# Head scatters by tile, expert results kept in SBUF, exponentials moved, and compares that read PSUM

## The diff under test

- Each head scatter waits for its own tile of the projection, not for all; table2 is stored in five parts.
- The results of groups 5 and 6 (of 0 to 6) stay in SBUF in XN, whose columns of X2T earlier groups have used up; they are neither stored nor loaded. ORDER begins with group 5. The two diagonal matrices of the combine move.
- The Exps of the last three pieces stand between the experts of group 5, that of the last piece no longer behind group 6; the pieces 4 and 5 have other bounds. The last piece's sums are stored by SyncE.
- The first matmul of the carry between partitions runs behind the experts of group 0, not ahead of them.
- The table of numbers `which`, that the compares of `pick`, `choose` and `counted` read, lies in a PSUM bank in place of SBUF. It keeps its type (f16).

```diff
@@ -42,8 +42,9 @@
 PASS_AT, PREFIX_AT, COLUMNS_AT, STEPS = (None, 0, 200), 10, 32, 160
 COUNT_AT = PASS_AT[2] + COLUMNS_AT + STEPS + 4
 BUNCH = 8
-PIECES = ((0, 48), (48, 96), (96, 144), (144, 192), (192, 208), (208, 240), (240, 256))
-ORDER = (2, 3, 4, 0, 1, 5, 6)
+PIECES = ((0, 48), (48, 96), (96, 144), (144, 192), (192, 224), (224, 240), (240, 256))
+ORDER = (5, 2, 3, 4, 0, 1, 6)
+KEPT = GROUPS - 1
 SHARES = 48 * GROUPS
 BIG = 1.0e30
 ROUND = 12582912.0
@@ -205,7 +206,7 @@
         jrow = cut(RR, 5600, CH // 2)
         W1s = cut(RR, 0, KT, FF)
         bunches = [cut(RR, 6912 + 512 * i, 512).bitcast(F16).rearrange("p (k c) -> p k c", c=BUNCH) for i in range(5)]
-        which, of_edge, of_chunk = bunches[0], bunches[1:3], bunches[3:5]
+        numbers, of_edge, of_chunk = bunches[0], bunches[1:3], bunches[3:5]
         place16 = cut(RR, 9472, C2 // 2).bitcast(F16)
         lo16 = cut(RR, 9616, CH // 2).bitcast(F16)
         HID = [cut(RR, 2048 + 4096 * b, FM, 512) for b in range(2)]
@@ -267,7 +268,7 @@
         RS = sb("RS", [P, 2048])
         REC = cut(RS, 0, CH + 16, 4)
 
-        diag = [cut(xn_flat, NE * 4 * D + 8 * P * b, 2, 4 * P).rearrange("p e (t n) -> p e t n", t=4) for b in range(2)]
+        diag = [cut(xn_flat, NP + 512 * (GROUPS - 1) + 2 * P * b, 2, P) for b in range(2)]
         gT = [RS[0:NE, 512 * b:512 * b + 512] for b in range(2)]
         M2 = cut(RS, 0, P)
         MADD = cut(RS, P, P)
@@ -298,9 +299,17 @@
         y_of = lambda region, start, tiles: region[:, start:start + NE * tiles * D].rearrange(
             "p (e t d) -> p e t d", e=NE, t=tiles)
         Y = [y_of(RR, 1600, 4), y_of(RR, 1600 + NE * 4 * D, 4), y_of(RQ, 0, 4), y_of(RQ, NE * 4 * D, 4),
-             y_of(xn_flat, 0, 4), y_of(RT, 0, 4), y_of(RT, NE * 4 * D, 1)]
+             y_of(RT, 0, 4)]
+
+        def results(g, e):
+
+            if g < KEPT:
+                return Y[g][:, e, :, :]
+            at, tiles = (0, 4) if g < GROUPS else (512 * (GROUPS - 2), 1)
+            return cut(xn_flat, at + NP * (e // 2) + tiles * D * (e % 2), tiles, D)
 
         B = [ctx.enter_context(nc.psum_tensor(f"bank{i}", [P, 512], F32)) for i in range(8)]
+        which = B[4][:, :].bitcast(F16).rearrange("p (k c) -> p k c", c=BUNCH)
 
         table1 = nc.dram_tensor("table1", [NP, D], F32, kind="Internal").ap()
         recs = nc.dram_tensor("recs", [P * CH, 4], F32, kind="Internal").ap()
...
@@ -370,9 +379,8 @@
                                 A["L0_gnn_weight"][:, 64 * PARTS[r][c]:64 * PARTS[r][c] + 64]))
 
         def load_y(eng, g):
-            tiles = 4 if g < GROUPS else 1
             for e in range(NE):
-                eng.dma_start(Y[g][:, e, :, :], y_dram[e, g * 512:g * 512 + tiles * P, :].rearrange(
+                eng.dma_start(results(g, e), y_dram[e, g * 512:(g + 1) * 512, :].rearrange(
                     "(t p) d -> p t d", p=P)).then_inc(y_in[g], 16)
 
         block = ctx.enter_context(nc.Block())
@@ -425,8 +433,10 @@
             sp.wait_ge(seg_added, 4 + CH // 2)
             sp.dma_start(EW1, A["L0_ffn_W1"].rearrange("e (k p) n -> p e k n", p=P)).then_inc(experts_in, 16)
             sp.dma_start(EW2, A["L0_ffn_W2"].rearrange("e (k p) n -> p e k n", p=P)).then_inc(experts_in, 16)
-            sp.wait_ge(tab2_ready, 1)
-            sp.dma_start(table2.rearrange("(t p) f -> p t f", p=P), HT).then_inc(tab2_out, 16)
+            for n in range(PARTS_N):
+                sp.wait_ge(h_out, 2 + PART * n + PART)
+                sp.dma_start(table2.rearrange("(t p) f -> p t f", p=P)[:, PART * n:PART * n + PART, :],
+                             HT[:, PART * n:PART * n + PART, :]).then_inc(tab2_out, 16)
 
 
             def store_y(g):
@@ -438,22 +448,23 @@
             store_y(0)
             sp.wait_ge(begin_out, 16 * T)
             sp.dma_start(begin, firsts[0:P * C2, :].rearrange("(p c) f -> p c f", p=P)).then_inc(begin_in, 16)
-            with sp.Fori(1, GROUPS) as g:
+            with sp.Fori(1, KEPT) as g:
                 store_y(g)
-            for e in range(NE):
-                sp.wait_ge(eo_out, 2 + 8 * GROUPS + e + 1)
-                sp.dma_start(y_dram[e, (T - 1) * P:NP, :], y_ring[e][:, 0:D]).then_inc(y_out[e], 16)
+
+            last = len(PIECES) - 1
+            sp.wait_ge(sums_ready, last + 1)
+            sp.dma_start(sums2.rearrange("(p c) f -> p c f", p=P)[:, PIECES[last][0]:C2, :], G[:, PIECES[last][0]:C2, :]).then_inc(sums_out, 16)
 
             for s in range(4):
-                sp.wait_ge(y_out[s], 16 + 16 * (2 * GROUPS + 1))
+                sp.wait_ge(y_out[s], 16 + 16 * 2 * KEPT)
+            sp.wait_ge(eo_out, 2 + 8 * GROUPS + NE)
             for g in (2, 3, 4):
                 load_y(sp, g)
             sp.wait_ge(sums_out, 16 * len(PIECES))
             load_y(sp, 0)
             sp.wait_ge(corr_out, 16)
             sp.dma_start(carried, corr[0:NP, :].rearrange("(t p) f -> p t f", p=P)).then_inc(corr_in, 16)
-            for g in (1, 5, 6):
-                load_y(sp, g)
+            load_y(sp, 1)
 
             for i, g in enumerate(ORDER):
                 sp.wait_ge(combined, i + 1)
@@ -530,10 +541,10 @@
 
 
             gp.wait_ge(begins_ready, 1)
-            gp.wait_ge(tab2_ready, 1)
             for t in range(T):
+                gp.wait_ge(h_out, 2 + t + 1)
                 gp.indirect_dma_start(firsts, at_index(begini, t), HT[:, t, GH:2 * GH], None).then_inc(begin_out, 16)
-            gp.wait_ge(tab2_out, 16)
+            gp.wait_ge(tab2_out, 16 * PARTS_N)
             gp.wait_ge(idx2_ready, 1)
             gp.indirect_dma_start(head, None, table2, at_index(headi, 0)).then_inc(head_in, 16)
             for c in range(C2):
@@ -688,17 +699,21 @@
                     n, place, b = (2 * e + h, (2 * e + h) % 4, h) if tiles == 4 else (e, e, e % 2)
                     width = 2 * D if tiles == 4 else D
                     act.wait_ge(eo_done, 4 + 8 * g + n + 1)
-                    act.wait_ge(y_out[place], 16 + 32 * g + (16 * (e // 2) if tiles == 4 else 0))
-                    act.activation(y_ring[place][:, 0:width], B[4 + b][:, 0:width], ACT.Copy).then_inc(eo_out, 1)
-
-            def moe(g, tiles, between=None):
+                    if g < KEPT:
+                        act.wait_ge(y_out[place], 16 + 32 * g + 16 * (e // 2))
+                        keep = y_ring[place][:, 0:width]
+                    else:
+                        keep = results(g, e)[:, 2 * h:2 * h + width // D, :].rearrange("p t d -> p (t d)")
+                    act.activation(keep, B[4 + b][:, 0:width], ACT.Copy).then_inc(eo_out, 1)
+
+            def moe(g, tiles, between={}):
                 gelus(g, 0, tiles)
                 for e in range(NE):
                     if e + 1 < NE:
                         gelus(g, e + 1, tiles)
                     emit(g, e, tiles)
-                    if between and e == 1:
-                        between()
+                    if e in between:
+                        piece(between[e])
             def piece_out(k):
                 first, last = PIECES[k]
                 act.wait_ge(sums_ready, k + 1)
@@ -714,11 +729,8 @@
             for g in range(1, GROUPS - 1):
                 moe(g, 4)
                 piece(g - 1)
-            moe(GROUPS - 1, 4, lambda: piece(GROUPS - 2))
-            piece(GROUPS - 1)
+            moe(GROUPS - 1, 4, {1: 4, 2: 5, 3: 6})
             moe(GROUPS, 1)
-            piece(GROUPS)
-            piece_out(GROUPS)
             act.wait_ge(carry_go, 4)
             act.activation(weight, weight, ACT.Exp, scale=-1.0).then_inc(esc_done, 1)
             for merge in range(2):
...
@@ -941,10 +953,8 @@
 
 
 
-            pe.wait_ge(carry_go, 1)
-            mm(B[6][:, 0:2 * P], ones[:, :], DG[:, 0:2, :].rearrange("p a b -> p (a b)"), start=True, stop=True).then_inc(carry_done, 1)
-
             pe.wait_ge(experts_in, 32)
+            pe.wait_ge(h_out, 2 + T)
 
             def first(g, e, tiles):
                 n = P * tiles
@@ -972,7 +982,10 @@
                     if e + 1 < NE:
                         first(g, e + 1, tiles)
                     second(g, e, tiles)
-            for g in range(GROUPS):
+            moe(0, 4)
+            pe.wait_ge(carry_go, 1)
+            mm(B[6][:, 0:2 * P], ones[:, :], DG[:, 0:2, :].rearrange("p a b -> p (a b)"), start=True, stop=True).then_inc(carry_done, 1)
+            for g in range(1, GROUPS):
                 moe(g, 4)
             moe(GROUPS, 1)
             pe.wait_ge(carry_go, 2)
@@ -1003,14 +1016,17 @@
                 pe.wait_ge(gt_out, i + 1)
                 if i >= 2:
                     pe.wait_ge(gb_added, i - 1)
-                pe.wait_ge(y_in[g], 16 * NE)
+                if g < KEPT:
+                    pe.wait_ge(y_in[g], 16 * NE)
+                else:
+                    pe.wait_ge(eo_out, 2 + 8 * GROUPS + NE)
                 for j in range(4 if g < GROUPS else 1):
                     o = B[2 + 2 * (i % 2) + j // 2][:, D * (j % 2):D * (j % 2) + D]
```

(23 more changed lines are left out.)

## The program it belongs to

```python
xn = _layernorm(x, axis=-1)
x = x + gnn(xn, src, dst, edge_weight, ...) + mix(xn[None], ...)[0]
x = x + ffn(_layernorm(x, axis=-1)[None], ..., edge_index)[0]

def gnn(x, edge_row, edge_col, edge_weight, weight, gamma, beta):   # 50,000 edges
    support = x @ _hamilton(weight)
    msgs = edge_weight[:, None] * support[edge_col]
    agg = jax.ops.segment_sum(msgs, edge_row, num_segments=n)
    ...
    return jnp.tanh(y)

def ffn(x, W_gat, att_src, att_dst, ..., W1, b1, W2, b2, edge_index):
    h = (x_flat @ W_gat).reshape(M, HEADS, NUM_EXPERTS)
    loops = jnp.arange(M, dtype=edge_index.dtype)
    src = jnp.concatenate([edge_index[0], loops])      # 32,768 edges and a loop per node
    dst = jnp.concatenate([edge_index[1], loops])
    a_src = (h * att_src).sum(-1)
    a_dst = (h * att_dst).sum(-1)
    e = jax.nn.leaky_relu(a_src[src] + a_dst[dst], negative_slope=0.2)
    e_max = jax.ops.segment_max(e, dst, num_segments=M)
    ee = jnp.exp(e - e_max[dst])
    denom = jax.ops.segment_sum(ee, dst, num_segments=M)
    alpha = ee / (denom[dst] + 1e-16)
    msg = h[src] * alpha[:, :, None]
    agg = jax.ops.segment_sum(msg, dst, num_segments=M).reshape(M, HEADS * NUM_EXPERTS) + b_gat
    scores = _layernorm(agg, ln_gamma, ln_beta).reshape(M, HEADS, NUM_EXPERTS).mean(1)
    ...
    topk_s, topk_i = jax.lax.top_k(scores, TOP_K)      # 2 of 4 experts
    w = jax.nn.softmax(topk_s, axis=-1)
    for ei in range(NUM_EXPERTS):
        g = jnp.where(topk_i == ei, w, 0.0).sum(-1)
        hh = jax.nn.gelu(x @ W1[ei] + b1[ei], approximate=False)
        out = out + g[..., None] * (hh @ W2[ei] + b2[ei])
    return out
```

## Where the time went without the edit

| what | value |
|---|---|
| time, median of 3 (lowest to highest) | 1749.91 us (1745.77 to 1753.31) |
| the profiled execution's own time / its span | 1754.78 us / 1753.1 us |
| busy share: TensorE, VectorE, ScalarE, GpSimd | 73%, 65%, 29%, 66% |
| span by the chain of waits: PE, POOL, DVE, issue, DMA | 35%, 22%, 17%, 11%, 9% |
| segment stage, 720 to 780 us: busy PE, DVE, ACT, POOL | 47.3, 55.0, 24.3, 46.0 us of 60 |
| compares against the table of numbers, 640 to 1190 us (L1367, L1375, L1399) | 47, 60 and 32 of 128x1024 f16, 680 to 690 ns each |
| experts, 1290 to 1560 us: PE busy | 265.6 us of 270 |
| 1560 to 1607 us: PE busy | 39.8 us of 47 |
| last expert matmul ends (chain of waits) | 1625.2 us |
| combine, 1700 to 1753 us: DVE busy | 43.5 us of 53 |

### One profiled run, no edit

How to read it: one execution, slowest core, us unless ns; L and a number is a source line. 1 busy time by engine, 2 the same in 40 slices (tenths; PEclk the granted TensorE clock), 3 DMA queues, 4 the chain that set the end, 5 groups by cost and what they waited for, 6 DMA issues and landing times.

```text
span 1753.1 us, 19265 instructions
## 1 busy us (share of the span) xinstructions
PE 1280.1 (73%) x4677; PEld 785.4 (45%) x4677; DVE 1133.4 (65%) x3532; ACT 507.5 (29%) x986; POOL 1155.3 (66%) x1166
## 2 busy tenths in 40 slices
PE   0008891999996677777777777882999999997228
PEld 0006640555555344443344444652766666666113
DVE  7985539899886789998789998758400121122358
ACT  0004320222221433433443433313423333334010
POOL 2777777777777677777777777730277777777400
PEclk9999955999998589999689999556599999999555
DMA  5001300000000333333333333380012222122742
GB/s 152 8 2 38 96 2 2 2 2 3 2 2 2 104 97 100 101 100 97 101 103 102 99 101 100 94 140 7 8 43 58 46 59 72 37 63 63 224 110 74
DMA packets 103123, 114.57 MB, mean 65 GB/s; under 512 B 41815, under 2 KB 86389, under 8 KB 103029
## 3 DMA queue, kind: packets, MB, share of 16 engines
q0 software_dynamic: 43520, 62.08, 15.9%
q1 hardware_dynamic: 49436, 46.84, 8.3%
q10 hardware_dynamic: 10072, 4.58, 1.0%
HBM read 87.76 MB, written 25.65 MB: 65 GB/s over the span
## 4 chain that ended last, share of the span: by engine, by line
PE 35%; POOL 22%; DVE 17%; issue 11%; DMA 9%; ACT 4%; DVEq 1%; POOLq 0%; ACTq 0%; SPq 0%
POOL RR L543 13%; PE bank L898 10%; DMA RT<-table,POSI 7%; PE bank L870 5%; PE bank L860 5%; POOL RT L529 5%; PE bank L879 4%; ACT RT L643 3%; DVE X L1731 2%; PE bank L838 2%; PE bank L802 2%; POOL firsts L535 1%; PE bank L800 1%; POOL RR L552 1%; DVE RR L1061 1%
## 5 line engine op out<-in xcount | busy, mean ns | idle before, releaser
L529 POOL DMA_INDIRECT RT<-table,POSI x440 | 449.6, 1022 | 140.6 <-PE bank L898 68.9
L519 POOL DMA_INDIRECT recs<-RS,POSI x392 | 397.6, 1014 | 160.4 <-issue 123.3
L898 PE MATMUL bank<-RT 128*128 128x256 f32 x880 | 339.8, 477 | 148.1 <-ACT RT L643 89.6
L643 ACT ACTIVATE RT<-RR,RS 128x128 f32<-128x128 f16 x440 | 229.9, 525 | 351.6 <-PE bank L898 349.1
L543 POOL DMA_INDIRECT RR<-table,SRCSI x256 | 248.4, 970 | 82.5 <-issue 82.5
L898 PEld LDWEIGHTS bank<-RT 128*128 128x128 f32 x880 | 159.8, 219 | 303.6 <-ACT RT L643 203.9
L1322 DVE TENSOR_SCALAR RR<-iota,K,VAL 128x256 f16<-128x256 f16 x516 | 185.7, 360 | 12.7 <-PE bank L860 9.5
L954 PE MATMUL bank<-XN,RQ 128*128 128x512 f32 (+1 forms) x448 | 181.8, 560 | 13.8 <-ACT RT L683 13.7
L1323 DVE TENSOR_SCALAR RR<-iota,K,KI 128x256 f16<-128x256 f16 x516 | 189.5, 368 | 0.0
L965 PE MATMUL bank<-RQ,RT 128*128 128x256 f32 x800 | 176.1, 379 | 0.0
L965 PEld LDWEIGHTS bank<-RQ,RT 128*128 128x128 f32 x800 | 151.8, 190 | 28.2 <-issue 8.6
(11 more groups left out here) (383 smaller groups left out, 1750.7 us busy)
## 6 DMA issues: line engine op xcount, KB each, us to landing
RT<-table,POSI POOLq DMA_INDIRECT x440, 2.8
recs<-RS,POSI POOLq DMA_INDIRECT x392, 2.1
y_dram<-ring_n SPq DMA_DIRECT2D x24, 256.0 KB, 2.2
y_dram<-ring_t SPq DMA_DIRECT2D x24, 256.0 KB, 2.2
RQ<-in_L_ffn_W SPq DMA_DIRECT2D x2, 2048.0 KB, 11.5
RR<-table,SRCSI POOLq DMA_INDIRECT x256, 2.4
RQ<-y_dram SPq DMA_DIRECT2D x8, 512.0 KB, 7.4
RR<-y_dram SPq DMA_DIRECT2D x8, 512.0 KB, 10.4
```

The source lines that it names most:

```text
L519: gp.indirect_dma_start(recs, at_index(POSI, c), REC[:, c, :], None).then_inc(scattered[h], 16)
L529: gp.indirect_dma_start(ROWS[j % 16], None, table1, at_index(POSI, j)).then_inc(slot[j % 16], 16)
L643: act.activation(SW[j % 8], of_chunk[j // BUNCH % 2][:, :, j % BUNCH], ACT.Copy, scale=REC[:, j:j + 1, 2]).then_inc(sw_ready, 1)
L898: mm(B[j // 2 % 4][:, 0:D], SW[j % 8], ROWS[j % 16], start=(j % 2 == 0), stop=(j % 2 == 1)).then_inc(seg_done, 1)
```

## On the chip

The kernel now needs 2.5% less time.

The changed kernel takes 1706.51 us (median of 4, 1703.35 to 1709.15) against 1750.95 us; the ratio is 0.9754, with an interval of 0.9726 to 0.9782. The profiled execution took 1709.15 us, with a span of 1707.4 us.

A forecast was written before the change was run, and what follows sets the result against it. The prediction took GpSimd's stream of indirect transfers to set the pace in two stretches. From 1750 us it took 22 us for the segment stage and 19 us behind it, giving 1709 us, range 1695 to 1727 us.

The forecast's parts named there:

- Compares against GpSimd: Segment stage: compares reading one SBUF tensor, not two, stop stretching GpSimd's gathers; about 30 us for the stage, 22 us counted.
- The way to slower: Compares reading PSUM drop to one result per cycle, about 0.5 us more each, 70 us, giving 1775 us; chance of slower 0.05.
- Gathers 28 us earlier: Behind the segment stage: head scatters start with their projected tiles, so the 256 gathers start and end about 28 us earlier.
- That is not the gain: Behind the segment stage: the gathers' 28 us are not the gain, as the experts' matmuls end near 1616, not 1625 us.
- 19 us behind the segment stage: Sums leave near 1612 instead of 1631.33 us, so the node gathers and all behind them move by about 19 us.
- The stores and loads saved shorten nothing more: End of kernel: saved stores and loads gain nothing further, since the last 53 us are VectorE's combine with unchanged work.

## Review

### Why the prediction was right

The forecast was 1709 us with a range of 1695 to 1727; 1706.5 us were measured. The main cause is GpSimd's stream of indirect transfers, in two places of about equal worth. In the segment stage it goes faster, and with only the table of numbers put back into SBUF the kernel took 1726.91 us against 1706.51. Behind it, its edge gathers start 29 us earlier after the segment stage, together with exponentials placed so that this can be used; with both put back the kernel took 1725.46 us. The prediction had both places. The size of the first it had a little low, and in the second it named the wrong stretch of work; that the total came out within 3 us is partly luck.

- **Compares against GpSimd, forecast 22 us: right, in cause and nearly in size.** The prediction said that a compare with two SBUF inputs stretches the gather beside it, and that reading PSUM ends it. The stage from first to last gather fell from 582.5 to 558.0 us, and with the table back in SBUF it was 579.0 us. The mean gather took 1020 ns before, 964 ns after and 1014 ns with the table back. Of the 30 us that it estimated for the whole stage it counted 22, holding 8 back for VectorE's load and other delays. 24.6 us came, and that is all that the gathers' own durations lost; the idle time between them stayed at 133.8 us. So nothing was lost to VectorE (56.4 busy us of 60 between 720 and 780 us, 55.0 before); the 30 us were too many because they took the gathers down to 0.95 us, and their mean over the whole stage is now 0.966 us. The Trainium skill ("SBUF — State Buffer", Who interferes with whom) says that a VectorE instruction with two SBUF inputs contends with GpSimd instructions that read SBUF. The traces agree, for gathers that take their indices from SBUF: those that overlap a compare had a mean of 1.12 us, and 0.96 us with one input in PSUM.
- **The way to slower, compares at half speed from PSUM: did not come.** They took 682 ns against 687 ns for 128x1024 f16. By the Trainium skill ("VectorE: DVE Perf Modes", Why PSUM operands drop a tier) any PSUM operand caps a VectorE instruction at the speed mode 2x_1P, and at the slowest, 1x, only in f32. The trace agrees, as the f16 compare lost nothing. The 1775 us of this way were also not worked out in full: 1750 less the gain of 19 us, plus 70 us for slower compares, is 1801, so it takes off 26 us of slack without a source.
- **Gathers 28 us earlier, as each head scatter waits only for its own tile: right.** They started 53.4 us earlier after the first segment gather, 24.5 of that from the stage ahead, so 28.9 us. With the scatters behind the whole projection again they started 27.6 us later.
- **"That is not the gain", and 19 us behind the segment stage: the net was near, the parts were not.** The prediction said that the 28 us of the gathers would not count, that the experts' matmuls, freed of their wait for the late exponentials, would end 9 us earlier, and that the sums would leave 19 us earlier and bring all behind them along. 22.5 us were measured. The experts were half freed: TensorE still waits 3.85 us before the last tile, in place of 8.44, and they end 5.2 us earlier. The sums did better: the node gathers start 29.6 us earlier (54.1 - 24.5), since the last exponential ran some 5 us sooner than estimated and the last piece's store took 1.9 us in place of 5.8 (it has the same size, but goes out before the loads of the expert results and not among them). And the early gathers did count. With them alone the gain behind the segment stage is 8 us (1150.9 to 1142.7 us from the first segment gather to the end), with the moved exponentials alone nothing (1152.8), and both give 20.5. With late gathers the moved exponentials stop TensorE for 19.87 us; with late exponentials the gathered pieces lie idle.
- **"The stores and loads saved shorten nothing more": wrong, by about 4 us.** With the results of the last two groups stored and loaded back as before, and the last piece's sums stored by ScalarE, the kernel took 1714.01 us, 7 us more. About 4 of these lie in SyncE's queue, behind the last expert matmul; the rest comes from ScalarE's store, which holds TensorE back 8.25 us in place of 3.85. The prediction looked at VectorE's 53 us of combine, which indeed stayed the same (54.5 us from its start to the end in both traces), and not at the issuing engine ahead of it.
- **What it left out: 5 us given back, and what the time hangs on now.** The last node gather started 52.2 us earlier, the combine 47.0. SyncE waits for the last expert result (1597.2 us), then issues 16 loads of expert results in 21.4 us before the load of the carried sums, which left at 1618.66 us and took 11.41 us. With that load put behind one group's loads in place of four groups' the kernel took 1697.39 us, and the combine followed the last node gather after 29.8 us as before, in place of 35.1. So the experts' end and this queue bound the changed kernel, not the node gathers that the prediction followed. Node gathers that started some 10 us earlier than forecast, less what was lost behind them, leave 22.5 us beside the 19 forecast for this stretch.

Undone one at a time, the parts cost 19.1 us (compares), 20.5 us (heads and exponentials together) and 7.3 us (kept results, with the last store). That their sum is the 47 us of the whole change shows nothing, as they don't add: with heads and exponentials undone, the time from the last segment gather to the end was 595.1 us, the 594.8 us of the kernel before, though the results were still kept in SBUF. What keeping them brings shows only once the gathers and exponentials are early. By the timed ratios alone each part is certain only to some 6 us. What the other bounds of the pieces and the later matmul of the carry are worth is not shown.

### What to carry to other kernels

Look at the spread of the durations on an engine that runs back to back: a median of 949 ns with a mean of 1020 ns was a neighbour on another engine, and one operand moved to PSUM removed it at no cost to the neighbour. When a producer is made earlier, find who sits between it and its consumer in program order; the early gathers were worth 8 us and the moved exponentials nothing without each other, and 20.5 us together. Parts that depend on each other like this can't be priced by undoing them one at a time. And after everything has moved up, reread the queue of the engine that issues the transfers: the small load that ends the wait must not stand behind the large ones.

### What the runs showed of the hardware that was not expected

A compare with two SBUF inputs costs GpSimd's indirect DMA up to its own length: descriptor writing of 0.95 us took up to 1.60 us beside a compare of 0.69 us, and took 1.07 us at most in the changed kernel when only the compare was beside it. Issuing a plain load is not free for SyncE either: in a run of 20 loads of 512 KB each, the first four took 0.38 to 0.51 us to issue and those from the seventh on mostly 1.4 to 2.3 us, so 16 of them held the queue for 21.4 us. Why they grow was not tested; the DMA engines were busy all the time from 1600 to 1620 us. And a store that waits for its data in a computing engine's program costs more than its issue: in the run where ScalarE had to store the last sums, it stood idle for 4.5 us there, and TensorE waited 8.25 us for the gelus behind it, where it waited 3.85 us with the store in SyncE's program.
